# Half of the probability sums to VectorE in the last head group, the norm one group earlier

### Which function is being tuned?

```
def _mha_layer(q, k, v, Wq, bq, Wk, bk, Wv, bv, gamma, beta):
    Q, K, V = relu(q @ Wq + bq), relu(k @ Wk + bk), relu(v @ Wv + bv)
    scores = einsum('hbqd,hbkd->hbqk', Qh, Kh) / sqrt(dh)
    scores = where(key_mask == 0.0, NEG, scores)
    attn = softmax(scores, axis=-1) * query_mask
    out = einsum('hbqk,hbkd->hbqd', attn, Vh)
    out = out.transpose(1, 2, 0, 3).reshape(B, Sq, d) + q
    return _layer_norm(out, gamma, beta)      # std with ddof=1, eps 1e-8
for i in range(3):
    enc = _mha_layer(q, k, v, ...)
    enc = leaky_relu(enc @ Wff[i] + bff[i], 0.2) + enc
    q, k, v = (enc, enc, enc)
...
mask = |ctx_pos - ctx_index_per_token| <= 1   # third block: three near keys for each token
```

### What does the change do?

In the last group GpSimd sums only the first head of each tile, and VectorE sums the second head (a copy for the first tile of a chunk, then additions). ScalarE's next exponential and the matmul with ones wait for both. The norm of the first batch entry starts in the third group (statistics at steps 1 and 4, square roots at ScalarE's step 6, scales at 7, normalisation at 8 to 15), and its multiplication by gamma and addition of beta follow in the last group at steps 1 and 4. In the stage behind the third layer ScalarE's weight scaling, its three squares and its three relu steps are placed between its other work. In the window stage behind it VectorE takes the remainders of both first products before it splits the first.

```
@@ AttentionSems
-        self.triangle = s[25]
+        self.triangle, self.second_summed = s[25:27]
@@ attention_gpsimd
                 e.wait_ge(s.p_ready, r * A.steps + t.index + 1)
-                p, total = PB[:, t.index % 2, 0, :, :], PSUMS[:, t.c, :, :]
+                heads = slice(0, 1 if r == A.n - 1 else 2)
+                p, total = PB[:, t.index % 2, 0, heads, :], PSUMS[:, t.c, heads, :]
...
+    def second_head_vector(e, A, t):
+
+        r = A.n - 1
+        e.wait_ge(A.s.p_ready, r * A.steps + t.index + 1)
+        p, total = PB[:, t.index % 2, 0, 1, :], PSUMS[:, t.c, 1, :]
+        if t.first:
+            e.wait_ge(A.s.denominated, 2 * r + t.c - 1)
+            e.tensor_copy(total, p).then_inc(A.s.second_summed, 1)
+        else:
+            e.drain()
+            e.tensor_tensor(total, total, p, ALU.add).then_inc(A.s.second_summed, 1)
@@ denominators
             e.wait_ge(s.summed, 2 * g + c + 1)
+            if g == A.n - 1:
+                e.wait_ge(s.second_summed, (c + 1) * A.nt0)
@@ norm_scalar
-        if idx == 7:
+        if idx == 6:
             for c in range(NC // B):
                 square_root(e, nm, c)
-        for t in {8: (0, 1), 9: (2,), 10: (3,), 11: (4,), 12: (5,), 13: (6,), 14: (7,)}.get(idx, ()):
+        if idx > 7:
+            t = idx - 8
@@ norm_vector
-        if idx in (3, 5):
-            e.drain()
-            statistics(idx // 2 - 1)
-        if idx == 7:
+        if r == 0 and idx in (1, 4):
+            e.drain()
+            statistics(idx // 4)
+        if r == 0 and idx == 7:
             for c in range(NC // B):
                 scales(c)
-        if idx in (12, 15):
-            c = idx // 3 - 4
+        if r == 1 and idx in (1, 4):
+            c = idx // 4
@@ attention_scalar
                     if A.sums:
                         need(e, s.tile_summed, g * A.nt + (t.index - 1))
+                        if r == A.n - 1:
+                            need(e, s.second_summed, t.index - 1)
...
-                if A.norm is not None and r == A.n - 1:
+                if A.norm is not None and r == A.n // B:
                     norm_scalar(e, A.norm[0], t.index)
@@ attention_vector
-                if A.norm is not None and r == A.n - 1:
-                    norm_vector(e, *A.norm, idx)
+                if A.sums and r == A.n - 1 and idx < A.nt:
+                    second_head_vector(e, A, A.tiles[idx])
+                if A.norm is not None and r >= A.n // B:
+                    norm_vector(e, *A.norm, r - A.n // B, idx)
@@ window_prepare_scalar: split in three helpers
+    def near_weights_scalar(e):
...
+    def hot_square(e, hot, j):
+        e.wait_ge(ld.masks, 16)
+        e.activation(HOT[0:SC, j, :], IDX[0:SC, :], ACT.Square, bias=SHIFT[0:SC, j:j + 1]).then_inc(hot.squared, 1)
+
+    def hot_ready(e, hot, j):
+        e.wait_ge(hot.squared, j + 1)
+        e.activation(HOT[0:SC, j, :], HOT[0:SC, j, :].bitcast(F32), ACT.Relu, scale=-1.0, bias=1.0)
@@ window_vector
+        def remainder(i):
+            e.wait_ge(z.rounded, i + 1)
+            e.tensor_tensor(QF[:, i % 2, 0:query_items[i].n], query_product(i), query_part(i, 0), ALU.subtract)\
+                .then_inc(z.taken, 1)
...
         for i in range(KT):
-            split(i)
+            remainder(i)
+        e.drain()
+        for i in range(KT):
+            rest(i)
@@ scalar's stage behind the third layer
-        for c in range(2, NC):
-            square_root(e, ln1[2], c)
-            normalise(e, ln1[2], c, X, Y3, "unbiased")
-            if c == 2:
-                near_products_scalar(e, wd)
-                take_turned(e, tn1f, c, col("gamma", "beta", 2))
+        square_root(e, ln1[2], 2)
+        near_weights_scalar(e)
+        normalise(e, ln1[2], 2, X, Y3, "unbiased")
+        for j in range(2):
+            hot_square(e, hot, j)
+        near_products_scalar(e, wd)
+        take_turned(e, tn1f, 2, col("gamma", "beta", 2))
+        square_root(e, ln1[2], 3)
+        hot_square(e, hot, 2)
+        normalise(e, ln1[2], 3, X, Y3, "unbiased")
+        hot_ready(e, hot, 0)
         take_turned(e, tn1f, 3, col("gamma", "beta", 2))
-        window_prepare_scalar(e, hot)
+        for j in range(1, NEAR):
+            hot_ready(e, hot, j)
```

More of the change, by code:

```diff
@@ L740, in attention @@
         A.sums = dh == 64 and self_keys
-        A.s = sems(stage, AttentionSems, 26)
+        A.s = sems(stage, AttentionSems, 27)
         A.nh = 4 if dh == 16 else 2
@@ L1244, in norm_scalar, with norm_vector @@
                 z.then_inc(nm.normed, 1)
-    def norm_vector(e, nm, l, idx):
+    def norm_vector(e, nm, l, r, idx):
         statistics, scales, add_bias = ln_steps(e, nm, X, "unbiased", 1e-8, add=Y3,
                                                 weighted=(X, row(RB, ROWS_L1, f"beta{l}")))
-        if idx in (3, 5):
+        if r == 0 and idx in (1, 4):
             e.drain()
-            statistics(idx // 2 - 1)
-        if idx == 7:
+            statistics(idx // 4)
+        if r == 0 and idx == 7:
             for c in range(NC // B):
                 scales(c)
-        if idx in (12, 15):
-            c = idx // 3 - 4
+        if r == 1 and idx in (1, 4):
+            c = idx // 4
             e.wait_ge(nm.normed, c + 1)
@@ L2566, in window_prepare_gpsimd @@
             e.tensor_copy(W3.bd[3 + j].rearrange("p (d h) -> p d h", h=8), W3.bd[j].rearrange("p (h d) -> p d h", h=8))
-    def window_prepare_scalar(e, hot):
+    def near_weights_scalar(e):
         e.wait_ge(ld.w2, 64)
@@ L2815, in window_vector, with rest @@
     def window_vector(e, s, z):
+        def remainder(i):
+            e.wait_ge(z.rounded, i + 1)
+            e.tensor_tensor(QF[:, i % 2, 0:query_items[i].n], query_product(i), query_part(i, 0), ALU.subtract)\
+                .then_inc(z.taken, 1)
         def split(i):
+            remainder(i)
+            e.drain()
+            rest(i)
+        def rest(i):
             r = QF[:, i % 2, 0:query_items[i].n]
-            e.wait_ge(z.rounded, i + 1)
-            e.tensor_tensor(r, query_product(i), query_part(i, 0), ALU.subtract).then_inc(z.taken, 1)
-            e.drain()
             e.tensor_copy(query_part(i, 1), r)
```

### What does the profiler show before the change?

One profiled execution on the slowest core, in us unless ns is written; L12 is line 12 of the kernel. 1 busy time (PEld: TensorE's weight loads), 2 busy tenths in 40 slices (PEclk: granted clock), 3 DMA queues, 4 the chain that ended last, 5 costly groups with the idle time before them and its releaser, 6 DMA issues.

```text
span 1604.4 us, 21621 instructions
## 1 busy us (share of the span) xinstructions
PE 1357.6 (85%) x7242; PEld 772.6 (48%) x7242; DVE 1051.8 (66%) x2633; ACT 749.7 (47%) x1048; POOL 567.4 (35%) x448
## 2 busy tenths in 40 slices
PE   5879999998789878779999878799996779788896
PEld 3422333332278766544444345444442567545796
DVE  4577777777654367667556558675565778676654
ACT  5405555555777345423333535233334634344664
POOL 3001111111320042206776832178877147101312
PEclk8959999999989998979999979799998879899998
DMA  7952333320000001453431205724400020630001
GB/s 248 267 110 43 60 63 59 60 41 2 27 0 1 1 1 66 145 161 76 93 79 43 83 17 178 201 51 93 93 27 0 27 34 11 150 82 2 1 1 53
DMA packets 79848, 110.29 MB, mean 69 GB/s; under 512 B 16575, under 2 KB 55673, under 8 KB 77945
## 3 DMA queue, kind: packets, MB, share of 16 engines
q1 hardware_dynamic: 79737, 108.91, 27.3%
HBM read 70.55 MB, written 37.80 MB: 68 GB/s over the span
## 4 chain that ended last, share of the span: by engine, by line
PE 39%; POOLq 20%; DVE 17%; issue 9%; ACT 6%; DVEq 3%; DMA 2%; SPq 2%; POOL 1%; ACTq 0%
POOLq L1079 20%; PE banks L1178 5%; PE banks L1531 5%; PE banks L1516 5%; PE banks L1120 4%; PE banks L2076 3%; DVE max_parts L1347 3%; PE banks L1153 3%; PE banks L2102 2%; DVE mask_rows L1343 2%; DVE scratch L1343 2%; PE banks L1131 1%; DMA stacks<-neg_max_parts 1%; PE banks L571 1%; PE banks L1109 1%
## 5 line engine op out<-in xcount | busy, mean ns | idle before, releaser
L1308 ACT ACTIVATE x_feat<-banks,key_bias 128x1024 f32<-128x1024 f32 x160 | 176.5, 1114 | 276.0 <-PE banks L1160 217.3
L1078 POOL TENSOR_TENSOR x_feat<-x_feat 128x1024 f32<-128x1024 f32 x112 | 275.4, 2459 | 78.7 <-ACT x_feat L1308 66.9
L1120 PE MATMUL banks<-stacks 128*128 128x512 f32 (+4 forms) x640 | 230.4, 408 | 35.2 <-DVE max_parts L1336 10.3
L1178 PE MATMUL banks<-x_feat,v_group 128*32 128x512 f32 (+4 forms) x1312 | 233.4, 572 | 19.6 <-ACT x_feat L1308 18.1
L1308 ACT ACTIVATE x_feat<-banks 128x1024 f32<-128x1024 f32 (+2 forms) x224 | 178.9, 840 | 123.3 <-PE banks L1153 121.5
L1120 PEld LDWEIGHTS banks<-stacks 96*128 96x128 bf16 (+1 forms) x640 | 77.4, 139 | 225.7 <-DVE max_parts L1336 87.1
L1090 POOL TENSOR_SCALAR_AFFINE_SELECT x_feat<-x_feat 128x256 f32<-128x256 f32 x128 | 53.9, 422 | 290.8 <-ACT x_feat L1308 289.4
L1153 PE MATMUL banks<-stacks 99*128 99x512 bf16 (+3 forms) x512 | 132.4, 348 | 24.2 <-ACT x_feat L1308 13.6
L1336 DVE CUSTOM_DVE_ANT_0 scratch<-banks,mask_rows 128x512 f32<-128x512 f32 x128 | 88.3, 689 | 57.2 <-PE banks L1120 57.1
L1159 PE MATMUL banks<-stacks 128*128 128x512 f32 x256 | 111.9, 437 | 9.5 <-DMA stacks<-neg_max_parts_r 9.5
L1516 PE MATMUL banks<-stacks 128*128 128x512 f32 x384 | 101.0, 401 | 9.6 <-DVE stacks L1498 8.5
(11 more groups left out here) (293 smaller groups left out, 2463.6 us busy)
## 6 DMA issues: line engine op xcount, KB each, us to landing
stacks<-q_parts_r SPq DMA_DIRECT2D x18, 512.0 KB, 12.0
stacks<-k_parts_r SPq DMA_DIRECT2D x18, 512.0 KB, 13.8
q_parts_r<-stacks SPq DMA_DIRECT2D x16, 512.0 KB, 3.1
k_parts_r<-stacks SPq DMA_DIRECT2D x16, 512.0 KB, 3.4
v_group<-v SPq DMA_DIRECT2D x14, 512.0 KB, 15.2
stacks<-q_parts SPq DMA_DIRECT2D x16, 384.0 KB, 4.9
w_even<-in_w SPq DMA_DIRECT2D x4, 1024.0 KB, 6.7
stacks<-q_parts SPq DMA_DIRECT2D x16, 256.0 KB, 5.4
```

The costliest lines, as they stand in the source:

```text
L1078: e.tensor_tensor(total, total, p, ALU.add)
L1120: m = e.matmul(PS[:, bank, at:at + wide], q[0:rows, h, qt * P:(qt + 1) * P], keys[0:rows, h, k0:k0 + wide], start=True, stop=True, skip_gr ...
L1178: m = e.matmul(PS[w * h:w * (h + 1), bank, t.q0:CH], V[:, h, :], PB[:, t.index % 2, h // 2, h % 2, 0:CH - t.q0], start=t.first, stop=t.las ...
L1308: e.activation(dst, PS[:, 2 * (st % 2):2 * (st % 2) + 2, 0:CH - t.q0], ACT.Exp, scale=A.scale, bias=bias).then_inc(s.p_ready, 1)
```

### How long did it take before?

| | before |
|---|---|
| median of 3 runs | 1604.05 us (1598.64 to 1607.56) |
| the profiled execution, its own time | 1606.15 us |
| its span in the profile | 1604.4 us |
| TensorE busy | 1357.6 us (85%) |
| VectorE busy | 1051.8 us (66%) |
| ScalarE busy | 749.7 us (47%) |
| GpSimd busy | 567.4 us (35%) |
| share of L1079 (GpSimd's queue) in the chain that ended last | 20% |
| mean granted TensorE clock | 0.921 |

### What happened to the run time?

Run time went down by 1.6%.

With the change the kernel took 1576.90 us (median of 4 runs, 1575.25 to 1579.82) against 1603.45 us before (median of 4, 1598.64 to 1607.56). The ratio is 0.9843, 95% interval 0.982 to 0.9866: 26.6 us or 1.6% faster, almost twice the 13.5 us that the prediction's sum gave. The median lies 0.1 us under the low end of the stated range. The profiled execution after has a span of 1573.5 us.

The account below looks back on a forecast made before the run. The prediction took GpSimd to bound the kernel where the change acts. Its terms, -15 + 8 - 6.5 = -13.5 us, gave 1590.5, stated as 1590 us, with a range from 1577 to 1600.

Parts of the forecast that it names:

- the last group's gain: Last group of each of two attention layers: ends near 42 us, 7 to 8 us less, -15 us in all.
- What bound the group: Last group: GpSimd's sums, 2.72 us each, set the tile's time; once they halve, TensorE sets the pace.
- The third group: Third group of each layer: takes over norm work; two table loads and slowed sums cost +4 us each, +8.
- The two engines' disturbance: Last group: VectorE's and GpSimd's operations slow each other, adding 1 to 2 us to about 40.
- The fear that this would serialise the group into losing its gain: Last group: both engines' operations run one after the other, saving only 2 us a layer; time 1607; no separate chance.
- The later stages: Behind the layers: spread squares and second step free about 4.5 us, window stage's early remainder about 2; -6.5 us.

### Why the prediction had the direction right and the size wrong

**The main cause.** In the last of four groups of each attention layer GpSimd summed both heads' probabilities (2.7 us a tile) and the norm of the first batch entry ran on ScalarE and VectorE beside it. The change halves GpSimd's sums and takes most of the norm out. The last group, counted to the next stage's start, fell from 55.7 and 54.6 us to 43.15 and 43.14 us, 24.0 us in all, of which the third groups gave 4.7 back. ScalarE's reordered work in the stage behind the third layer brought another 4.5 to 6.8 us, and the whole gained 26.6. Neither part does it alone. With only the sums split the groups took 50.3 us; with only the norm moved 49.2 and 49.1 us, GpSimd's sums following each other with gaps of 0.18 us; with both 43.1 and 43.2 us.

**How the two parts add up.** Each alone leaves the other's limit in place. With the split alone the norm's operations delayed VectorE's half of the sums and its copy of the output bank; TensorE stood still for 3.6 us at one place and was granted 0.90 of full clock over the group. With the move alone GpSimd held ScalarE for 23.2 us, and TensorE got 0.92. With both, TensorE sets the pace, with scores every 2.13 us in most tiles, and it is granted 1.00. In the last groups of both layers the split alone gained 9.7 us, the move alone 12.1 us and both 24.0 us, some 2 us more than the two added up. Taken from a second profile with the attention code of before (last groups of 55.8 and 55.4 us), the surplus is little over 1 us. The medians of the times do not show it: 12.1 us for the split alone, 9.9 for the move alone, 15.9 for the two together (95% interval 9.6 to 23.5). So the parts add up; more than that is not shown.

Stops of TensorE were followed by a lower clock. In the kernel before, in the last group of the third layer, TensorE stopped for 4.2 us; in the 2.1 us after it the granted clock was 0.50, its lower level of 1.2 GHz, and the four value matmuls of a tile took 1.98 us instead of 1.08.

```profile
1212.56 1.11 ACT L1308 ACTIVATE x_feat<-banks,key_bias 128x1024 f32<-128x1024 f32 x1
...
1215.26 0.68 DVE L1443 COPY o_feat<-banks 128x512 f32<-128x512 f32 x1
...
1216.09 1.98 PE L1178 MATMUL banks<-x_feat,v_group 128*64 128x512 f32 x4 [4.17 <-ACT x_feat L1308]
...
1220.68 1.08 PE L1178 MATMUL banks<-x_feat,v_group 128*64 128x512 f32 x4
```

The profile puts that stop down to ScalarE. But the tile's exponential had ended at 1213.67 us, and the program makes a chunk's first value matmuls wait for VectorE's copy of the output bank as well, which ended at 1215.94, behind the norm's small operations: by the code and the times, it was the copy.

**The step that missed: the last group's gain.** The prediction said that the last group would end near 42 us, 7 to 8 us less in each layer. The 42 us were nearly right (43.1). The base was not: the 42 us held the denominators, transposes and the end, while the 49.3 us from which they were taken off ended with GpSimd's last sum, 5.3 us before the next stage.

```profile
1236.99 3.11 POOL L1078 TENSOR_TENSOR x_feat<-x_feat 128x1024 f32<-128x1024 f32 x1 [0.18 <-issue]
```

Counted alike, 54.6 us in the third layer and 55.7 us in the second stood against 42, which is 12.6 and 13.7 us; the measured gain is 11.5 and 12.5 us. This one term was 9 us short over both layers. (The prediction gives its figures as the second layer's; they are the third's. The second layer's last group is alike, with GpSimd busy for 43.47 us.)

**What bound the group, half right.** The prediction called the kernel bound by GpSimd and gave the norm's removal from the group no term of its own. In the kernel before, in the third layer's last group, ScalarE waited 9.6 us for those sums and 10.4 us for TensorE's scores. With the sums split and the norm left where it was, the last groups gained 9.7 of the 24.0 us. The rest needed the norm out of the group.

**The third group, over-priced.** It was priced at 4 us more in each layer for two table loads and slowed sums. It grew by 0.9 and 3.8 us in the first profile. In a second profile of the same kernel it was 53.9 us in the second layer and 51.9 in the third, against 52.7 and 49.8 before, where before and after were granted the same clock (0.97, 1.00): 1.1 and 2.1 us. Where the attention code of before was profiled again, the second layer's third group took 51.2 us at 1.00, 1.6 us less than at 0.97. So it cost 3 to 6 us in all instead of 8, by which pair of profiles is taken. That TensorE was busy for 48 of 49.8 us had suggested more.

**The two engines' disturbance, right in kind and too low.** The prediction had about 40 us for the group without it, and set 1 to 2 us a layer aside for it. Without the second head's sum the last group took 40.1 us, so VectorE's adds, waits for them included, cost 3.1 us a layer. VectorE's add of 128x512 takes 0.69 us alone and 1.80 us when it starts with GpSimd's 1.28 us sum. The Trainium skill, "SBUF — State Buffer", section "SBUF: two separate sides", says that an operation of VectorE with two inputs in SBUF and one of GpSimd share a pair of ports as an exclusive lock, held for a whole instruction. The trace agrees: the add ends 0.54 us after GpSimd's sum. The fear that this would serialise the group into losing its gain did not come true, although the two did run one after the other, because together they take 1.8 us of a tile's 2.13.

**The later stages, about right.** 4.5 us were forecast for ScalarE's squares moved into its idle time; that reordering alone took the stage behind the third layer from 40.3 to 35.8 us, and over all profiles that stage took 39.4 to 40.3 us with the old order and 33.4 to 35.8 with the new. About 2 us were forecast from taking the second remainder early in the window stage. TensorE's first query product started 6.0 us after the stage's start in the three profiles with the early remainder and 8.5 us in the five without, but the stage took 98.5 us as before in the first profile. Over all profiles it took 95.8, 96.2 and 98.5 us with the early remainder and 98.3, 98.4, 98.5, 100.5 and 100.8 us without. That is 2.4 us less in the mean, with overlapping values, and no run changed this alone. So the earlier start is shown; a gain of the whole stage is likely, not shown.

So the total missed by one mis-based term of 9 us and one over-priced by 2 to 5 us, both on the same side.

### What carries over to other kernels?

Take the "before" and the "after" of a stretch between the same two events; a stage's drain (here 5.3 us) is easily counted on one side only. When two things share a stretch, a slow engine in the tile loop and intruding work on the others, removing either leaves the other: here each alone brought 9.7 and 12.1 us of 24.0. Run each alone and both together before putting the gain down to one. Halving a sum between GpSimd and VectorE did not let the halves run side by side here (1.80 us for an add that takes 0.69 alone), so what had to fit in a tile's 2.13 us was the two one after the other.

### What did the runs show of the hardware?

- The last group repeated to 0.1 us in three profiles of kernels with both parts, but the stage behind it was granted different clocks after equally dense groups: 0.84 with the old order of ScalarE's work there, 0.89 and 1.00 with the new. With the same code it took 33.4 us at 1.00 and 35.5 us at 0.89: a stage of a single profile can be off by 2 us.
- VectorE's operations on four elements a partition can be long: in the kernel before one took 2.25 us beside a GpSimd sum and ended with it (at 1213.44 us, the sum at 1213.41), where the same line took 0.16 us at 1255.77 us with GpSimd idle. In the second layer it was 2.24 us.
- A change of ScalarE's function and back cost 2.9 us from the first table load to the next exponential (two loads of 1.28 us and two roots). The Trainium skill, "ScalarE: Activation LUTs", section "What ACT_TABLE_LOAD costs", gives 1283 ns for a load and about 1380 ns for a drain beside it; the trace agrees with the load, and here no such drain shows.
